# Masking scores by a ScalarE relu and a GpSimd subtraction instead of a VectorE product

### What does this kernel compute?

```python
Q = (x_text @ Wq).reshape(Bb, Tt, H, DH)            # 4 batches, 256 queries, 4 heads of 32
K = (x_vision @ Wk).reshape(Bb, Gg, H, DH)          # 1601 keys
scores = jnp.einsum('bthd,bghd->bhtg', Q, K) / np.sqrt(DH).astype(np.float32)
scores = jnp.where(vision_mask[:, None, None, :], scores, -jnp.inf)
topv, topi = jax.lax.top_k(scores, K_TOP)           # K_TOP = 32
probs = jax.nn.softmax(topv, axis=-1)
attn = jnp.zeros_like(scores).at[bi, hi, ti, topi].set(probs)
attn_mean = attn.mean(axis=1)
V = x_vision @ Wv
c_t = jnp.einsum('btg,bgd->btd', attn_mean, V)
```

### What was edited?

VectorE's masking product goes. In its place ScalarE computes `short = relu(2^100 * (threshold - score))`, which is 0 for a score that is kept and huge for one below the threshold; GpSimd subtracts it from the score (in four pieces of at most 401 columns); and the exponential of what is left, written over the scores, is the masked probability at once. The scaled threshold `sthr` is a new small GpSimd operation. GpSimd's additions of the heads are cut in the same pieces. ScalarE's order in step `k = 2` changes: it does the relus of heads 2 and 3, then the copy of scores, and then the exponentials of heads 2 and 3, which stood ahead of the copy.

```diff
+STEEP = 2.0 ** 100
+PIECE = 401
...
@@ GpSimd @@
+            def in_pieces(out, in0, in1, op, done):
+                for lo in range(0, G, PIECE):
+                    hi = min(lo + PIECE, G)
+                    ins = pool.tensor_tensor(out[:, lo:hi], in0[:, lo:hi], in1[:, lo:hi], op)
+                ins.then_inc(done, 1)
+
+            def cut_off(t, k):
+                pool.wait_ge(short_ready, NH * t + k + 1)
+                sk = s[:, t % 2, k, :]
+                in_pieces(sk, sk, short[:, k % 2, :], ALU.subtract, less_ready)
...
                 if 1 <= t <= B * R and k == 1:
+                    su = s[:, (t - 1) % 2]
+                    pool.wait_ge(top_ready, t)
+                    if t >= 2:
+                        pool.wait_ge(short_ready, NH * (t - 1))
+                    pool.tensor_scalar(sthr[:, :], top[:, (t - 1) % 2, :, TOPK - 1], STEEP, None, ALU.mult).then_inc(sthr_ready, 1)
+                    cut_off(t - 1, 0)
+                    cut_off(t - 1, 1)
                     pool.wait_ge(lnsum_ready, t)
                     pool.tensor_tensor(ebias[:, :], ngmax[:, :], lnsum[:, :], ALU.subtract).then_inc(ebias_ready, 1)
                 if 1 <= t <= B * R and k == 2:
-                    su = s[:, (t - 1) % 2]
+                    cut_off(t - 1, 2)
+                    cut_off(t - 1, 3)
                     pool.wait_ge(masked_ready, NH * (t - 1) + 2)
                     if t >= 2:
                         pool.wait_ge(aT_ps, 4 * (t - 1))
-                    pool.tensor_tensor(avg[:, :], su[:, 0, :], su[:, 1, :], ALU.add).then_inc(added, 1)
+                    in_pieces(avg, su[:, 0, :], su[:, 1, :], ALU.add, added)
                 if 1 <= t < B * R and k == 3:
                     pool.wait_ge(masked_ready, NH * t)
-                    pool.tensor_tensor(su[:, 2, :], su[:, 2, :], su[:, 3, :], ALU.add).then_inc(added, 1)
+                    in_pieces(su[:, 2, :], su[:, 2, :], su[:, 3, :], ALU.add, added)
                     pool.wait_ge(added, 3 * (t - 1) + 2)
-                    pool.tensor_tensor(avg[:, :], avg[:, :], su[:, 2, :], ALU.add).then_inc(added, 1)
+                    in_pieces(avg, avg, su[:, 2, :], ALU.add, added)
@@ ScalarE @@
+            def shortfall(t, k):
+                act.wait_ge(sthr_ready, t + 1)
+                if NH * t + k >= 2:
+                    act.wait_ge(less_ready, NH * t + k - 1)
+                A(short[:, k % 2, :], s[:, t % 2, k, :], ACT.Relu, scale=-STEEP,
+                  bias=sthr[:, k:k + 1]).then_inc(short_ready, 1)
+
             def exponents(t, k):
                 act.wait_ge(ebias_ready, t + 1)
-                if NH * t + k >= 2:
-                    act.wait_ge(masked_ready, NH * t + k - 1)
-                A(prob[:, k % 2, :], s[:, t % 2, k, :], ACT.Exp, bias=ebias[:, k:k + 1]).then_inc(prob_ready, 1)
+                act.wait_ge(less_ready, NH * t + k + 1)
+                A(s[:, t % 2, k, :], s[:, t % 2, k, :], ACT.Exp, bias=ebias[:, k:k + 1]).then_inc(masked_ready, 1)
...
                 if k == 1 and 1 <= t <= B * R:
                     exp_top(t - 1)
+                    shortfall(t - 1, 0)
+                    shortfall(t - 1, 1)
...
                     if k == 2:
-                        exponents(t - 1, 2)
-                        exponents(t - 1, 3)
+                        shortfall(t - 1, 2)
+                        shortfall(t - 1, 3)
                 if g + AHEAD < TILES and k == 2:
                     evacuate(g + AHEAD)
+                if k == 2 and 1 <= t <= B * R:
+                    exponents(t - 1, 2)
+                    exponents(t - 1, 3)
@@ VectorE @@
             def checked(t):
                 dve.wait_ge(flags_moved, 16 * (t + 1))
+                if t >= 1:
+                    dve.wait_ge(less_ready, NH * t)
...
-            def masked(t, k):
-                dve.wait_ge(prob_ready, NH * t + k + 1)
-                sk = s[:, t % 2, k, :]
-                STT(out=sk, in0=sk, scalar=top[:, t % 2, k, TOPK - 1:TOPK], in1=prob[:, k % 2, :],
-                    op0=ALU.is_ge, op1=ALU.mult).then_inc(masked_ready, 1)
...
-                        masked(t - 1, 0)
-                        masked(t - 1, 1)
-                    if k == 2:
-                        masked(t - 1, 2)
-                        masked(t - 1, 3)
```

More of the change, by code:

```diff
@@ L174, in build @@
         att = sb("att", [P, 3 * LD])
-        prob = att[:, 0:2 * G].rearrange("p (u g) -> p u g", u=2)
+        short = att[:, 0:2 * G].rearrange("p (u g) -> p u g", u=2)
         aT = att[:, 2 * G:2 * G + GC * P].rearrange("p (g t) -> p g t", g=GC)
-        scratch = prob[:, 0, :]
+        scratch = short[:, 0, :]
         avg = sb("avg", [P, G])
@@ L187, in build @@
         ebias = sb("ebias", [P, NH])
+        sthr = sb("sthr", [P, NH])
         counts = sb("counts", [P, NH])
@@ L266, in build @@
         ssum_ready = sem("ssum_ready"); lnsum_ready = sem("lnsum_ready"); ebias_ready = sem("ebias_ready")
-        prob_ready = sem("prob_ready"); masked_ready = sem("masked_ready"); aT_ps = sem("aT_ps")
+        sthr_ready = sem("sthr_ready"); short_ready = sem("short_ready"); less_ready = sem("less_ready"); masked_ready = sem("masked_ready"); aT_ps = sem("aT_ps")
         aT_ready = sem("aT_ready"); c_ps = sem("c_ps"); c_ready = sem("c_ready")
@@ L1477, in _ @@
                         checked(t - 1)
-                    if k == 1:
-                        if g >= TILES:
-                            summed(t - 1)
-                        masked(t - 1, 0)
-                        masked(t - 1, 1)
-                    if k == 2:
-                        masked(t - 1, 2)
-                        masked(t - 1, 3)
[L1486 to L1491, removed]
+                    if k == 1 and g >= TILES:
+                        summed(t - 1)
+                    if k == 2 and t == B * R:
+                        for h in (2, 3):
+                            dve.wait_ge(masked_ready, NH * (t - 1) + h + 1)
+                            dve.wait_ge(added, 3 * (t - 1) + h - 1)
+                            TTN(avg[:, :], avg[:, :], s[:, (t - 1) % 2, h, :], ALU.add).then_inc(added, 1)
                 for b, i in () if early else tails_at(g):
```

### Where does the old version spend its time?

How to read it: one execution, slowest core, us unless ns; L and a number is a source line. 1 busy time by engine, 2 the same in 40 slices (tenths; PEclk the granted TensorE clock), 3 DMA queues, 4 the chain that set the end, 5 groups by cost and what they waited for, 6 DMA issues and landing times.

```text
span 811.8 us, 8479 instructions
## 1 busy us (share of the span) xinstructions
PE 524.3 (65%) x2610; PEld 389.7 (48%) x2610; DVE 652.2 (80%) x1963; ACT 397.4 (49%) x630; POOL 194.6 (24%) x125
## 2 busy tenths in 40 slices
PE   3146064463656488567677687986887955687396
PEld 2125043352445365323435366763666744576286
DVE  3989999999999987969897989878989698473312
ACT  1415403363152143547764859747588485761152
POOL 0349303910810100004050231302313023110100
PEclk9667576686788789855859898998799986899789
DMA  8000000000000240000001000010000000000000
GB/s 251 33 0 1 0 0 0 1 0 0 1 0 1 72 173 1 0 1 1 2 4 29 0 2 0 1 39 1 0 2 0 2 8 0 1 1 2 6 1 6
DMA packets 6749, 13.07 MB, mean 16 GB/s; under 512 B 2237, under 2 KB 5418, under 8 KB 6314
## 3 DMA queue, kind: packets, MB, share of 16 engines
q1 hardware_dynamic: 6698, 12.48, 4.9%
HBM read 11.81 MB, written 0.52 MB: 15 GB/s over the span
## 4 chain that ended last, share of the span: by engine, by line
DVE 48%; PE 24%; ACT 12%; issue 11%; POOL 2%; DMA 1%; SPq 1%; DVEq 0%; POOLq 0%; ACTq 0%
DVE cand L1279 6%; PE M L993 5%; PE TT L982 5%; DVE big L1094 5%; DVE big L1355 5%; DVE big L1100 4%; DVE big L1087 4%; DVE mixed L1044 3%; DVE shared L1074 3%; PE M L905 2%; PE S L831 2%; ACT big L586 2%; ACT att L616 2%; DVE cand L1294 2%; DVE top L1298 2%
## 5 line engine op out<-in xcount | busy, mean ns | idle before, releaser
L831 PE MATMUL S<-ctxT,QT 97*128 97x512 f32 (+1 forms) x256 | 119.2, 618 | 43.4 <-ACT big L586 32.1
L1279 DVE MAX8 cand<-big 128x8 f32<-128x57 f32 (+1 forms) x896 | 126.6, 204 | 1.2 <-ACT big L586 1.2
L831 PEld LDWEIGHTS S<-ctxT,QT 97*128 97x128 f32 x256 | 55.8, 228 | 108.3 <-issue 65.0
L754 PE MATMUL S<-early,sel 96*128 96x256 bf16 x128 | 26.6, 349 | 112.0 <-DVEq L1102 74.5
L1094 DVE TENSOR_TENSOR_SCAN big<-big 128x1024 f32<-128x1024 f32 x32 | 87.7, 2782 | 3.8 <-ACT big L521 1.6
L377 POOL TENSOR_SCALAR rstd<-mv 128x2 f32<-128x2 f32 x28 | 6.3, 226 | 347.3 <-DVE mv L1034 347.3
L521 ACT ACTIVATE big<-big,a_neg 128x255 f32<-128x255 f32 x128 | 52.1, 494 | 67.0 <-DVEq L1076 67.0
L764 PE MATMUL M<-big,ident 128*128 128x256 f32 x256 | 78.4, 475 | 3.1 <-DVE big L1100 3.1
L982 PE MATMUL TT<-x2T,moe_w 128*128 128x256 f32 x256 | 70.3, 424 | 11.0 <-ACT shared L652 10.7
L754 PEld LDWEIGHTS S<-early,sel 96*128 96x128 bf16 x128 | 12.9, 116 | 123.1 <-DVEq L1102 79.5
L764 PEld LDWEIGHTS M<-big,ident 128*128 128x128 f32 x256 | 63.0, 252 | 16.5 <-issue 4.1
(11 more groups left out here) (260 smaller groups left out, 1026.0 us busy)
## 6 DMA issues: line engine op xcount, KB each, us to landing
moe_w<-in_moe_w SPq DMA_DIRECT2D x2, 2048.0 KB
ctxT<-in_ctxT SPq DMA_DIRECT2D x4, 600.4 KB
wts<-in_wts SPq DMA_DIRECT2D x1, 1444.0 KB, 7.3
dft<-in_dft SPq DMA_DIRECT2D x1, 768.0 KB, 11.0
rows<-in_rows SPq DMA_DIRECT2D x1, 644.5 KB, 10.4
xs_<-in_x SPq DMA_DIRECT2D x1, 512.0 KB, 4.4
V<-in_conv SPq DMA_DIRECT2D x1, 512.0 KB, 8.2
idft<-in_idft SPq DMA_DIRECT2D x1, 512.0 KB, 12.4
```

The lines of the kernel that those rows point to most:

```text
L831: mm(S[:, 512 * q:512 * q + w], QT[:, k, r * P:(r + 1) * P], ctxT[:, b % 2, 512 * q:512 * q + w], start=True, stop=True).then_inc(s_ps, 1)
L1279: link(nc.vector.max(cand[:, g % 2, q, :], s[:, t % 2, k, q * SEG:end]), q == NSEG - 1)
```

### How long did it take before?

| what | value |
|---|---|
| time, median of 3 runs | 813.64 us (813.51 to 818.52) |
| span of the profiled execution | 811.8 us |
| VectorE (DVE) busy | 652.2 us, 80% |
| TensorE (PE) busy | 524.3 us, 65% |
| ScalarE (ACT) busy | 397.4 us, 49% |
| GpSimd (POOL) busy | 194.6 us, 24% |
| chain that ended last | DVE 48%, PE 24%, ACT 12%, issue 11%, POOL 2% |

### What was predicted before the run?

It took VectorE as busiest, ScalarE close behind, and the hand-off order as deciding: ScalarE 12.5 us later per tile, 100 us over eight, less 28 and 27 us absorbed, leaves about 45 us, so 858 us, range 825 to 895.

### Faster or slower?

Run time went up by 12.7%.

The changed kernel takes 921.94 us (median of 4 runs, 916.55 to 922.8) against 816.08 us of the kernel before (median of 4): a ratio, estimated over the runs, of 1.127, 95% interval 1.122 to 1.132. It is slower by about 106 us. Ratios compare fast executions only; one that takes over 1.5% longer than the fastest of its kernel counts as slow, and there is one such execution, in the last experiment. The profiled execution has a span of 919.8 us against 811.8 us, 108.0 us more.

The account below looks back on a forecast made before the run.

Parts of the forecast that it names:

- about 12.5 us later in each tile: ScalarE's delay per tile: 10.7 us line plus 3.3 us relus 0 and 1, less 1.5 us old wait; 100 us over eight.
- The wait that was named: ScalarE's copy of the next tile's first scores waits for GpSimd's first addition, behind relu 2 and subtractions 2 and 3.
- VectorE's 59 us of products: Mask products taken off VectorE, 7.5 us per tile; the opposing case, about 785 us, had half of that come through.
- the discount: Of ScalarE's 100 us delay, 28 us of VectorE waits absorb some and some 27 us more vanish; about 45 us remain.
- some 27 us more: Assumed part of ScalarE's delay that vanishes in its waits for TensorE and in tiles without expert work.
- The line from the relu of head 2 to the copy: Relu 2, subtractions 2 and 3 and GpSimd's addition ahead of the copy: 1.6 + 3 x 3.0 = 10.7 us.
- The old wait of the copy: ScalarE's wait for GpSimd's first addition before the change, 1.46 us at 562.71 us, subtracted as 1.5 us per tile.
- openly: The last tile pays its part of ScalarE's delay openly; no size given.

Follow-up runs that it names:

- the last experiment: Changed kernel with relu and subtraction on 8 of 1601 columns and the exponentials of heads 2 and 3 ahead of the copy: 801.16 us, 0.9799 of the kernel before.

### Why was the prediction right in direction and wrong in size?

**Main cause.** The change put GpSimd's 32 subtractions (119.7 us, 3.74 us per head on average) into the one line of hand-offs that sets the pace: relu on ScalarE, subtraction on GpSimd, addition on GpSimd, and only then the copy of the next scores and the remaining exponentials on ScalarE. The kernel went from 816.1 to 921.9 us. With the subtraction cut to 8 of 1601 columns and everything else in place it took 866.2 us, so 56 of the 106 us hang on the subtraction. With the relu cut instead, 898.1 us: 24 us. With both cut, 829.5 us: 92 us. What was left over the kernel before (818.7 us beside that run) is ScalarE's new order: with both cut and the exponentials put ahead of the copy again, the kernel took 801.2 us, another 28 us less and 17 us under the kernel before. Part of the subtractions' price is order too: with the addition of heads 0 and 1 moved ahead of the last two subtractions, and no work left out, the kernel took 883.7 us, 38 us less.

**What held.** The forecast was slower, because ScalarE would come to the copy about 12.5 us later in each tile. The wait that was named, the copy's for the addition, rose from 6.1 to 53.8 us and was the largest new wait of ScalarE. VectorE's 59 us of products were not counted as a gain, and none is to be seen. The tiles became 12.7 us longer on average (345.0 to 433.7 us for seven), but that this equals the 12.5 us is luck: single tiles grew by 4.3 to 18.9 us, and the two figures are made of different terms, as follows.

**What failed.** The step was the discount: of the 100 us by which ScalarE would run late over eight tiles, 28 us of its waits for VectorE's search and "some 27 us more" of its waits for TensorE and in tiles without expert work were to absorb over half, leaving about 45 us. Of the waits for VectorE 15 us were absorbed (28.3 to 13.4 us). Of those for TensorE nothing was absorbed in sum: up to the last tile's top list they came to 83.8 us before and 91.4 us after, the two largest unchanged with 22.8 us at the copy of the context and 18.1 us at the copies of the values. Nor did tiles without expert work absorb it: the experts' products begin at 481 us before and 517 us after, and the two tiles that end ahead of that grew by 10.4 and 13.0 us. The two largest do not shrink when ScalarE is late, because TensorE's matmuls there wait for ScalarE themselves or come behind others that do: the copy of the context at 588.68 us before and the one at 588.60 us after both came after 3.26 us of idleness, behind ScalarE's last copy of the turned average. So a delay moves the wait and does not fill it. ScalarE was busy 236 of 360 us between 340 and 700 us before, and 278 of 450 us between 340 and 790 us after: 42 us more work, and 48 us more idleness. TensorE's experts also waited longer for ScalarE's gelu (10.7 to 63.2 us).

**What was missized beside it.** The line from the relu of head 2 to the copy was put at 10.7 us, with 3.02 us for each of two subtractions and an addition; it was 12.0 us in the tile shown, where each of the three took 3.44 us (6.88 us for the two subtractions, 3.45 us for the addition). The average of 3.74 us comes from the subtractions of heads 0 and 1, 8.00 us for the two, which stand ahead of the bias of the exponentials. That bias cost 13.0 us that were not in the sum, and the exponentials and their table loads waited another 7.5 us for GpSimd. These happened to outweigh the 15 us that were absorbed. The old wait of the copy was put at 1.5 us in every tile and came to 6.1 us in all. The last tile, said to pay "openly" but given no number, paid 18.1 us, 10.0 of them up to the last addition of its heads.

The Trainium skill, in GPSIMD Engine Reference, section Key points, says of elementwise work that VectorE is about twice as fast as GpSimd. The trace agrees roughly: in the kernel before, the addition into `avg` of 128x1601 took 1.82 us on VectorE and 3.02 us on GpSimd, and the masking product of 1.88 us was replaced by a subtraction of 3.74 us on average, not counting the relu.

**What stays open.** Cutting GpSimd's additions in pieces was not tried by itself; a 1601-column addition went from 3.02 us to about 3.45 us. The granted clock of TensorE in the attention part, a mean over stretches at its two levels (1.2 and 2.4 GHz; in the kernel after 0.50 from 422.0 to 428.8 us, when no matmul ran, and 1.00 from 409.1 to 417.0 us), fell from 0.83 to 0.76 of the higher one, and its first expert matmuls went from 424 to 449 ns on average. From 340 us to the end the same 1708 matmuls were busy 347.6 us before and 357.4 us after. So, as an estimate from these rows, the lower clock made the matmuls at most about 10 us longer, and it cannot be the main part of the 106 us; how much of the 10 us reached the end was not separated.

### What carries over to other kernels?

An operation moved off the busiest engine is worth its busy time only if that engine ends the waits; here 59 us of VectorE work were worth about 17 us (10 to 23 by the interval) even when almost nothing took their place. Before adding a step to a chain over engines, write down the line from the producer to the instruction that frees the buffer, and count every operation that the in-order queue of each engine puts ahead of it. Do not count on the waits of a delayed engine to absorb the delay where the engine waited for itself follows on the delayed one: here 15 of an assumed 55 us were absorbed.

### What did the runs show of the hardware that was not expected?

A GpSimd subtraction of 128x401 took 975 ns on average and an addition of the same shape 900 ns, but it is not the operation that makes the difference: in the tile shown the eight pieces of the first pair of heads took 8.00 us and those of the second pair 6.88 us, 860 ns each, as the additions did (3.45 us for four). It is so in all eight tiles (7.96 to 8.43 us and 6.86 to 7.05 us). VectorE's work at the same time does not explain it: with the addition moved ahead, the second pair of one tile took 6.85 us from 418.47 us on, with VectorE busy 5.52 of 6.80 us; in the changed kernel a first pair took 7.99 us from 462.39 us on, with VectorE busy 3.78 of 8.00 us. The cause stays open.

Some small VectorE instructions stretch while GpSimd works (the search's MAX8 does not, 204 ns before and 203 ns after). Writing the expert choice `oh` (8 elements per partition) took 289 ns before and 835 ns on average in the kernel after, where GpSimd's subtractions run at that time in three of four cases; in the fourth, from 889.58 us on, with GpSimd idle, it took 0.28 to 0.29 us:

```profile
L1466 DVE TENSOR_SCALAR oh<-iota,lidf,wtop 128x8 f32<-128x8 f32 x8 | 6.7, 835 | 0.1
```

In the kernel before it was one VectorE product of 2 elements that took 2.80 us, to the end of a GpSimd addition (VectorE, then GpSimd):

```profile
498.33 2.80 DVE L1431 TENSOR_TENSOR wtop<-wtop 128x2 f32<-128x2 f32 x1
```

```profile
498.10 3.02 POOL L466 TENSOR_TENSOR avg<-big 128x1601 f32<-128x1601 f32 x1 [6.46 <-DVE big L1355]
```

They end at 501.13 and 501.12 us. In the changed kernel, beside the short pieces, the same product took 0.60 us on average against 2.14; in the three runs with the subtraction cut to 8 columns, where no long GpSimd operation ran beside it, 0.16 us. The Trainium skill, in GPSIMD Engine Reference, section Specifications, says that the two engines share their SBUF interfaces, with contention for VectorE instructions in a two-port mode or with two SBUF inputs; for the product, which has two SBUF inputs, the trace agrees, with those 2.80 us.
